# End stage of an AdaLN block: loads split over two queues, reciprocal root by ScalarE's square root and one correction, and six of sixteen tiles normalised on VectorE

**Profile.** One profiled execution on the slowest core, in us unless ns is written; L12 is line 12 of the kernel. 1 busy time (PEld: TensorE's weight loads), 2 busy tenths in 40 slices (PEclk: granted clock), 3 DMA queues, 4 the chain that ended last, 5 costly groups with the idle time before them and its releaser, 6 DMA issues.

```text
span 458.6 us, 8285 instructions
## 1 busy us (share of the span) xinstructions
PE 373.8 (82%) x2653; PEld 323.1 (70%) x2653; DVE 355.7 (78%) x1370; ACT 267.0 (58%) x814; POOL 193.1 (42%) x211
## 2 busy tenths in 40 slices
PE   2678999999999999999999999988266467999300
PEld 0557889998998998998998998877164334888300
DVE  3767898899989989999989889976576673566176
ACT  1448798887887887877887886873010002443004
POOL 3028775833632642652553444442100017774500
PEclk9679999999999999999999999999759959999855
DMA  9894000000000000000000000000099006440053
GB/s 189 275 326 95 1 1 1 2 1 1 1 2 1 1 2 1 1 1 1 1 2 1 1 1 2 1 1 2 16 289 294 1 4 50 48 29 19 2 181 91
DMA packets 34298, 22.27 MB, mean 49 GB/s; under 512 B 15528, under 2 KB 31288, under 8 KB 34128
## 3 DMA queue, kind: packets, MB, share of 16 engines
q1 hardware_dynamic: 32016, 19.89, 16.1%
q0 software_dynamic: 1280, 1.67, 4.1%
q10 hardware_dynamic: 960, 0.20, 0.2%
HBM read 17.16 MB, written 5.57 MB: 50 GB/s over the span
## 4 chain that ended last, share of the span: by engine, by line
PE 47%; DVE 26%; ACT 15%; issue 5%; DMA 4%; SPq 1%; POOL 1%; POOLq 0%; ACTq 0%; DVEq 0%
PE banks L706 10%; PE banks L708 9%; PE banks L707 9%; ACT S L576 7%; PE banks L747 5%; PE banks L920 5%; ACT pT L589 4%; PE banks L908 4%; DVE kT L1079 4%; DVE pT L1079 3%; ACT u_r L601 3%; DVE S L1074 2%; DMA xr<-in_L_attn_x_dram 2%; PE banks L867 2%; DVE nw L959 2%
## 5 line engine op out<-in xcount | busy, mean ns | idle before, releaser
L484 POOL TENSOR_TENSOR S<-S,rowinv 128x512 f32<-128x512 f32 x64 | 93.8, 1468 | 131.9 <-DVE rowinv L1101 131.8
L576 ACT ACTIVATE S<-S,rowmin 128x128 f32<-128x128 f32 (+1 forms) x256 | 113.7, 448 | 39.2 <-DVE rowmin L1074 39.2
L1074 DVE CUSTOM_DVE_ANT_0 S<-banks,bias_sb 128x128 f32<-128x128 f32 (+1 forms) x256 | 75.9, 352 | 17.0 <-PE banks L708 16.9
L1079 DVE TENSOR_TENSOR pT<-banks,pT 128x512 fp32r<-128x512 f32 x96 | 65.6, 684 | 6.4 <-ACT pT L589 5.0
L747 PE MATMUL banks<-ident,S 128*128 128x128 f32 x384 | 57.6, 272 | 2.3 <-DVE pT L1079 1.6
L589 ACT ACTIVATE pT<-banks 128x512 fp32r<-128x512 f32 x96 | 56.2, 585 | 3.5 <-PE banks L747 3.5
L647 ACT ACTIVATE gT<-banks,b_sb 128x320 f32<-128x320 f32 x32 | 16.9, 527 | 68.3 <-PE banks L908 68.0
L576 ACT ACTIVATION_READ_ACCUMULATOR S<-S,rowmin 128x1 f32 x256 | 49.1, 192 | 0.0
L706 PE MATMUL banks<-pT,h_r 128*128 128x512 f32 (+1 forms) x128 | 43.9, 343 | 4.9 <-DVE pT L1079 2.8
L747 PEld LDWEIGHTS banks<-ident,S 128*128 128x128 f32 x384 | 44.2, 139 | 3.6 <-DVE pT L1079 2.3
L1079 DVE TENSOR_TENSOR kT<-banks,kT 128x512 fp32r<-128x512 f32 x64 | 42.8, 684 | 4.1 <-ACT kT L617 3.9
(11 more groups left out here) (218 smaller groups left out, 874.8 us busy)
## 6 DMA issues: line engine op xcount, KB each, us to landing
mod<-mod_dram SPq DMA_DIRECT2D x1, 2304.0 KB, 10.5
bias_sb<-band_dram SPq DMA_DIRECT2D x1, 2048.0 KB, 10.4
w_sb<-in_L_ffn_W_dram SPq DMA_DIRECT2D x1, 2048.0 KB, 13.5
y_got<-ye_dram SPq DMA_DIRECT2D x4, 512.0 KB, 5.5
ye_dram<-zeros SPq DMA_DIRECT2D x1, 1024.0 KB, 13.7
h_dram<-hn SPq DMA_DIRECT2D x1, 1024.0 KB, 7.2
ye_dram<-hn SPq DMA_DIRECT2D x1, 1024.0 KB, 9.4
out_dram<-out_sb SPq DMA_DIRECT2D x4, 256.0 KB, 2.3
```

Of the source, the lines that this page charges most:

```text
L484: t_(part, part, rowinv[:, r, HG * k:HG * k + HG].unsqueeze(2) .to_broadcast([P, HG, hi - lo]), op=ALU.mult).then_inc(normed, 1)
L576: nc.scalar.activation(part, part, ACT.Exp, scale=-1.0, bias=rowmin[:, r, k:k + 1], accum_out=rowsum[:, r, k:k + 1]).then_inc(expd, 1)
L1074: v.tensor_tensor_reduce(out=dst, in0=src, in1=row, scale=-1.0, scalar=3e38, op0=ALU.add, op1=ALU.min, accum_out=rowmin[:, r, col:col + 1] ...
L1079: return v.tensor_tensor(dst, src, high.bitcast(f32), op=ALU.subtract)
```

**Starting point.**

| what | us |
|---|---|
| median of three runs | 460.67 |
| the profiled execution: its own time | 460.33 |
| its span in the trace | 458.6 |
| DVE busy | 355.7 (78% of the span) |
| ACT busy | 267.0 (58%) |
| PE busy | 373.8 (82%) |
| last scattered write issued on GpSimd's queue | 432.33 |
| first load of the end stage issued | 434.47 |
| end of the last DVE operation (455.16 + 0.69) | 455.85 |

**Reference program.**

```python
mod = (silu(c) @ wmod)                         # six modulation vectors per batch entry
h = layernorm(x) * (1 + ca) + sa
x = x + ga * attention(h)                      # 16 heads, relative bias, causal
h = layernorm(x) * (1 + cb) + sb
# mixture of experts: router, top 2 of 8, capacity 320, experts with gelu
out = zeros.at[tok].add(y * gate)              # every token gets up to two expert rows
out = out.reshape(8, 256, 128) + h
x = x + gb * (layernorm(out) * gamma + beta)   # the stage of this change
```

**Modification.** Five loads take the place of four, of 2, 4, 4, 4 and 2 tiles; three are issued by SP and two by ACT. The statistics of a chunk are merged after the addition of the next chunk. ACT takes the square root of var + eps for all sixteen tiles; DVE takes its reciprocal and does one Newton step. For six tiles (12 to 15, then 10 and 11) DVE computes (h - mean) * ggb in one operation per tile, before the reciprocal root is known, and (that) * rstd + xr in a second one. The other ten tiles go through ACT and the two wide operations as before. The results stand in `hn`, not in `out_sb`. ACT uses its square root once, on a constant, ahead of its loads.

```diff
-    CHUNKS = ((0, 4), (4, 8), (8, 12), (12, 16))
-    ON_ACT = 3
-    OUT_ORDER = (0, 3, 1, 2)
+    CHUNKS = ((8, 10), (0, 4), (4, 8), (12, 16), (10, 12))
+    NORM_ACT, NORM_DVE = (1, 2, 0), (3, 4)
+    ACT_TILES = slice(0, 10)
...
+        def load_rows(queue, s):
+            lo, hi = CHUNKS[s]
+            queue.dma_start(y_got[:, lo:hi, :, :], by_token[:, lo:hi, :, :]).then_inc(ld_y[s], 16)
...
             sp.wait_ge(y_sent, 16 * PAIR * E // 2)
-            for s, (lo, hi) in enumerate(CHUNKS):
-                sp.dma_start(y_got[:, lo:hi, :, :], by_token[:, lo:hi, :, :]).then_inc(ld_y[s], 16)
+            for s in (0, 2, 4):
+                load_rows(sp, s)
...
-            for count, s in enumerate(OUT_ORDER):
+            for count, s in enumerate(NORM_DVE + NORM_ACT):
...
-            for s, (lo, hi) in enumerate(CHUNKS[:ON_ACT]):
-                act.wait_ge(fin_stats, 1)
-                for t in range(lo, hi):
+            nc.scalar.activation(root_of_one[:, :], ident[:, 0:1], ACT.Sqrt)
+            act.wait_ge(y_sent, 16 * PAIR * E // 2)
+            for s in (1, 3):
+                load_rows(act, s)
+
+            act.wait_ge(fin_var, 1)
+            nc.scalar.activation(nwt[:, 2, :], nwt[:, 0, :], ACT.Sqrt).then_inc(fin_root, 1)
+            act.wait_ge(fin_stats, 1)
+            for s in NORM_ACT:
+                for t in range(*CHUNKS[s]):
                     nc.scalar.activation(hn[:, t, :], hn[:, t, :], ACT.Identity, scale=rstd[:, t:t + 1],
                                          bias=rv[:, SPARE, t:t + 1]).then_inc(fin_norm, 1)
...
+            def merged(s):
+                dve.wait_ge(fin_stat, s + 1)
+                for t in range(*CHUNKS[s]):
+                    last = v.bn_aggr(mv[:, t, :], stats[:, t, :])
+                last.then_inc(fin_main, 1)
+
             for s, (lo, hi) in enumerate(CHUNKS):
                 dve.wait_ge(ld_y[s], 16)
                 v.tensor_tensor(hn[:, lo:hi, :], y_got[:, lo:hi, 0, :], y_got[:, lo:hi, 1, :], op=ALU.add
-                                ).then_inc(fin_main, 1)
-                dve.wait_ge(fin_main, s + 1)
+                                ).then_inc(fin_sum, 1)
+                if s >= 1:
+                    merged(s - 1)
+                dve.wait_ge(fin_sum, s + 1)
                 for t in range(lo, hi):
                     last = v.bn_stats(stats[:, t, :], hn[:, t, :])
-            last.then_inc(fin_main, 1)
-            dve.wait_ge(fin_main, len(CHUNKS) + 1)
-            for t in range(NT):
-                last = v.bn_aggr(mv[:, t, :], stats[:, t, :])
-            last.then_inc(fin_main, 1)
-            dve.wait_ge(fin_main, len(CHUNKS) + 2)
-            for j in range(RSQRT_STEPS):
-                rsqrt_step(j, rstd[:, :], nwt[:, 1, :], nwt[:, 2, :], nwt[:, 0, :], mv[:, :, 1]).then_inc(fin_chain, 1)
-                dve.wait_ge(fin_chain, j + 1)
-            v.scalar_tensor_tensor(rv[:, SPARE, :], mv[:, :, 0], -1.0, rstd[:, :], op0=ALU.mult, op1=ALU.mult
-                                   ).then_inc(fin_stats, 1)
-            for t in range(*CHUNKS[ON_ACT]):
-                last = v.tensor_scalar(hn[:, t, :], hn[:, t, :], mv[:, t, 0:1], rstd[:, t:t + 1],
-                                       op0=ALU.subtract, op1=ALU.mult)
-            last.then_inc(last_norm, 1)
+                last.then_inc(fin_stat, 1)
+
+            def centre(s):
+                dve.wait_ge(fin_main, s + 1)
+                for t in range(*CHUNKS[s]):
+                    last = v.scalar_tensor_tensor(hn[:, t, :], hn[:, t, :], mv[:, t, 0:1], ggb[:, t // TPB, :],
+                                                  op0=ALU.subtract, op1=ALU.mult)
+                last.then_inc(centred, 1)
...
+            centre(NORM_DVE[0])
+            merged(len(CHUNKS) - 1)
+            dve.wait_ge(fin_main, len(CHUNKS))
+            var, z, a = nwt[:, 0, :], nwt[:, 1, :], nwt[:, 2, :]
+            v.tensor_scalar(var, mv[:, :, 1], EPS, None, op0=ALU.add).then_inc(fin_var, 1)
+            centre(NORM_DVE[1])
+            dve.wait_ge(fin_root, 1)
+            v.reciprocal(z, a).then_inc(fin_chain, 1)
...
+            v.tensor_tensor(a, z, z, op=ALU.mult).then_inc(fin_chain, 1)
...
+            v.scalar_tensor_tensor(a, a, -0.5, var, op0=ALU.mult, op1=ALU.mult).then_inc(fin_chain, 1)
...
+            v.scalar_tensor_tensor(rstd[:, :], a, 1.5, z, op0=ALU.add, op1=ALU.mult).then_inc(fin_chain, 1)
...
+            v.scalar_tensor_tensor(rv[:, SPARE, ACT_TILES], mv[:, ACT_TILES, 0], -1.0, rstd[:, ACT_TILES],
+                                   op0=ALU.mult, op1=ALU.mult).then_inc(fin_stats, 1)
+            dve.wait_ge(centred, len(NORM_DVE))
+            for s in NORM_DVE:
+                for t in range(*CHUNKS[s]):
+                    last = v.scalar_tensor_tensor(hn[:, t, :], hn[:, t, :], rstd[:, t:t + 1], xr[:, t, :],
+                                                  op0=ALU.mult, op1=ALU.add)
+                last.then_inc(out_made, 1)
...
-            for count, s in enumerate(OUT_ORDER):
-                to_output(dve, s, (last_norm, 1) if s == ON_ACT else (fin_norm, CHUNKS[s][1]), count + 1)
+            for count, s in enumerate(NORM_ACT):
+                normed_ += CHUNKS[s][1] - CHUNKS[s][0]
+                to_output(dve, s, (fin_norm, normed_), count + 1)
```

More of the change, by code:

```diff
@@ L97, in adaln_attention_moe_kernel @@
         zeros = sb("zeros", [P, C])
+        root_of_one = sb("root_of_one", [P, 1])
         rt = sb("rt", [P, 11, NT, E])
@@ L192, in adaln_attention_moe_kernel @@
         y_sb = sb("y_sb", [P, E // 2, PAIR, C])
-        out_sb = sb("out_sb", [P, NT, C])
         b2_bc = sb("b2_bc", [P, E, C])
@@ L243, in adaln_attention_moe_kernel @@
         ld_y = [sem(f"ld_y{s}") for s in range(len(CHUNKS))]
-        ggb_made, xg_made, fin_main, fin_chain, fin_stats, fin_norm, scaled = (
-            sem(n) for n in ("ggb_made", "xg_made", "fin_main", "fin_chain", "fin_stats",
-                             "fin_norm", "scaled"))
+        ggb_made, xg_made, fin_sum, fin_stat, fin_main = (
+            sem(n) for n in ("ggb_made", "xg_made", "fin_sum", "fin_stat", "fin_main"))
+        fin_var, fin_root, fin_chain, fin_stats, fin_norm, centred, scaled = (
+            sem(n) for n in ("fin_var", "fin_root", "fin_chain", "fin_stats", "fin_norm", "centred", "scaled"))
         x_ready, x_copied = sem("x_ready"), sem("x_copied")
@@ L251, in adaln_attention_moe_kernel @@
         out_made, st_out = sem("out_made"), sem("st_out")
-        last_norm = sem("last_norm")
         block = ctx.enter_context(nc.Block())
@@ L274, in adaln_attention_moe_kernel @@
         STEPS = GROUPS + 2 * NHG + 1
+        by_token = ye_dram.rearrange("(t p k) n -> p t k n", p=P, k=2)
+        def load_rows(queue, s):
+            lo, hi = CHUNKS[s]
+            queue.dma_start(y_got[:, lo:hi, :, :], by_token[:, lo:hi, :, :]).then_inc(ld_y[s], 16)
         def to_output(dve, s, normed_, count):
@@ L283, in to_output @@
             dve.wait_ge(scaled, count)
-            nc.vector.tensor_tensor(out_sb[:, lo:hi, :], hn[:, lo:hi, :], xr[:, lo:hi, :], op=ALU.add
+            nc.vector.tensor_tensor(hn[:, lo:hi, :], hn[:, lo:hi, :], xr[:, lo:hi, :], op=ALU.add
                                     ).then_inc(out_made, 1)
@@ L383, in _ @@
             sp.wait_ge(zero_set, 1)
-            by_token = ye_dram.rearrange("(t p k) n -> p t k n", p=P, k=2)
             sp.dma_start(by_token[:, :, 1, :], zeros[:, :].unsqueeze(1).to_broadcast([P, NT, C])).then_inc(st_ye, 16)
@@ L401, in _ @@
             sp.wait_ge(y_sent, 16 * PAIR * E // 2)
-            for s, (lo, hi) in enumerate(CHUNKS):
-                sp.dma_start(y_got[:, lo:hi, :, :], by_token[:, lo:hi, :, :]).then_inc(ld_y[s], 16)
+            for s in (0, 2, 4):
+                load_rows(sp, s)
             out_tiles = out.rearrange("b (t p) n -> p (b t) n", p=P)
-            for count, s in enumerate(OUT_ORDER):
+            for count, s in enumerate(NORM_DVE + NORM_ACT):
                 lo, hi = CHUNKS[s]
                 sp.wait_ge(out_made, count + 1)
-                sp.dma_start(out_tiles[:, lo:hi, :], out_sb[:, lo:hi, :]).then_inc(st_out, 16)
+                sp.dma_start(out_tiles[:, lo:hi, :], hn[:, lo:hi, :]).then_inc(st_out, 16)
             sp.wait_ge(st_out, 16 * len(CHUNKS))
@@ new lines, in _ @@
+            centre(NORM_DVE[1])
+            dve.wait_ge(fin_root, 1)
+            v.reciprocal(z, a).then_inc(fin_chain, 1)
+            dve.wait_ge(fin_chain, 1)
+            v.tensor_tensor(a, z, z, op=ALU.mult).then_inc(fin_chain, 1)
+            dve.wait_ge(fin_chain, 2)
+            v.scalar_tensor_tensor(a, a, -0.5, var, op0=ALU.mult, op1=ALU.mult).then_inc(fin_chain, 1)
+            dve.wait_ge(fin_chain, 3)
+            v.scalar_tensor_tensor(rstd[:, :], a, 1.5, z, op0=ALU.add, op1=ALU.mult).then_inc(fin_chain, 1)
@@ new lines, in _ @@
+            dve.wait_ge(fin_chain, 4)
```

(6 more changed lines are left out.)

**Predicted.** VectorE was taken to bound the end stage. The terms -1.8 - 0.2 + 0.1 + 0.3 + 0.5 gave -1.1 us; the forecast was 459.4 us, allowing a little for a later first chunk, range 458.2 to 460.4.

**After the run.** Change in run time: -0.51%.

The changed kernel takes 458.98 us, the median of 13 runs, against 460.67 us; the ratio is 0.9949, 95% interval 0.9930 to 0.9968. That is 1.5 to 3.2 us less. The ratio is not the quotient of the two medians, which differ by 1.69 us (0.37%); 0.9949 stands for 2.3 us. The prediction was 459.4 us.

What follows compares the result with a forecast made beforehand.

Steps and rivals of the forecast that it cites:

- VectorE bounds the stage from the first landing on: End stage, from the first landed load at 438.4 us: VectorE bounds it, 17.45 us with only 0.8 idle.
- Up to rstd little is saved; the gain of 1.8 us is behind it, in six tiles finished in one operation each: Behind rstd to the last operation: 5.4 us instead of 7.2, 1.8 less; VectorE finishes six tiles in 1.75 us.
- The new stretch from merge to rv is as long as the old, 3.0 us for 2.9: Merge to ScalarE's start: fourteen small operations, 2.9 us, become 0.2 + 1.75 (six centrings) + 1.05, about 3.0 us.
- Five chunks and split merges add 0.3 us: Chunk statistics and merges on VectorE: five chunks and split merges cost some 0.3 us of overhead.
- The small first chunk lands no sooner, and VectorE then waits 0.5 us: Start of the loads: small chunk lands hardly before 438.4 us; VectorE takes 0.9 us, then waits about 0.5 for the second.
- Two queues share the same engines: Loads of the end stage: two queues share the same engines at about 350 GB/s, so half of what moves is ScalarE's chunk.
- The last store is half as large, perhaps 0.2 us less: End of the stage, after VectorE's last operation: the last store, 2.75 us before, is half as large, perhaps 0.2 us less.
- The feared table reload between root and normalising: ScalarE after the root: function-table reload, one of two strongest ways to not faster, giving about 460.9 us; no separate chance.

**Why the prediction was right in its time and wrong about where the gain sits.**

The prediction gave 459.4 us, faster by over 0.2% at 0.70; the measured median is 458.98, within its range of 458.2 to 460.4. It put the saving at 1.1 us by its sum and at 1.3 us by its forecast; the timed one is 1.69 us by the medians and 2.3 by the ratio, with an interval from 1.5 to 3.2 us. So the time lay in the range, but the saving was forecast too small. The step from the sum to the forecast is unsound too: a first chunk that lands later would put the time above the sum's 459.6 us, not at 459.4. The stage, from the first load's issue to the end of the span, is 2.46 us shorter in the traces (24.13 to 21.67).

**The main cause is the shorter reciprocal root.** Thirteen dependent VectorE operations of 0.21 us became one addition, a 0.22 us square root on ScalarE, and four small operations on VectorE. The addition, of eps to the variance, is called var below, and rv is the last small operation before the normalising. With the old thirteen put back into the changed kernel, the loads and the fused tiles kept, the stage grew by 1.89 us to 23.56 and the time was 0.9983 of the kernel before instead of 0.9949. With the root alone put into the kernel before, the stage fell by 1.53 us to 22.60, and the time was 0.9977 (0.9955 to 1.0000). With everything kept but the fused tiles, the stage of the changed kernel grew by 0.5 us, and the timing showed no difference (0.9947 for 0.9949).

Point by point:

- *VectorE bounds the stage from the first landing on.* Right from the third chunk on, 3.7 us after the first landing; until there the loads bound it in the changed kernel, with 1.16 us of waits. Behind it the 1.80 us that the old chain costs more there came out in the stage in full when it was put back.
- *Up to rstd little is saved; the gain of 1.8 us is behind it, in six tiles finished in one operation each.* The differences of the two traces are as forecast (5.47 us behind rv for 7.21, so -1.74). The reading was wrong, and this is the step that misplaced the gain. The centring, (h - mean) * ggb for six tiles, 1.56 us of work, had been moved ahead of rv, into the room that the shorter root made, and the prediction then credited the tail behind rv. With the fusing undone the tail grew by 1.64 us, while 1.04 us of centring left the stretch ahead of the root and gave back 0.82 (the rest had filled a gap before the last merge), and the other 0.5 us, which had lain in the wait for the root, gave back 0.14. Per tile in a row, two fused operations cost 0.26 us each; the old way costs 0.26 and about 0.33 for the two wide ones. Fusing saves some 0.07 us a tile, 0.4 us for six, and fills the 0.28 us of waiting for the root and the 0.22 us before the last merge; part of that goes in new waits for ScalarE's tiles, as the third addition to the end of the span is 0.63 us shorter.
- *The new stretch from merge to rv is as long as the old, 3.0 us for 2.9.* Measured 2.75 for 2.92: four tiles of centring 1.04, then 1.71. The term was +0.1 and came to -0.17; var to reciprocal took 0.60 us, against 0.46 us without the two centrings between.
- *Five chunks and split merges add 0.3 us.* This step failed. From the first addition to the last merge, less waits (1.16) and centring (1.04), VectorE took 9.28 - 2.20 = 7.08 us (440.24 to 449.52), against 7.32 before (438.40 to 445.72). Without the fused tiles, and so without centring in the stretch, it took 8.29 - 0.99 = 7.30 us (437.98 to 446.27): about as before, so that 0.2 us of the saving comes only with the centring that fills the gap before the last merge. What offsets the extra chunk is read from the traces; no run took the split merges out by themselves. With the merge between them, an addition no longer stands right ahead of the statistics that wait for it: a chunk of four took 1.51 us before (439.92 to 441.43), and 1.63 us now (445.61 to 447.24), of which 0.29 is the merge of four tiles, so 1.34 without it.
- *The small first chunk lands no sooner, and VectorE then waits 0.5 us.* The first half failed: the chunk landed 1.12 us sooner (2.81 us after the issue, for 3.93). The prediction had it held up by ScalarE's chunk, but with ScalarE's loads moved to SP's queue it landed after 2.70 us, nearly the same. The wait for the second chunk was 0.54 us, as forecast; a second wait, 0.62 us for the third chunk, was not foreseen. The net is +0.04, where +0.5 was booked: the early start is given back while VectorE waits for the loads behind it. With the first chunk of four tiles on one queue the landing was 1.09 us later, the waits were gone, and the stage was 21.28 us, against 21.51 with the small one first.
- *Two queues share the same engines.* Right: all loads on one queue gave 21.51 us against 21.67, within the 0.2 us by which three kernels with equal loads scatter. The Trainium skill, page "DMA: Bandwidth & Descriptors", section "Queues, rings and completion order", says that SP's and ScalarE's queues are rings on the same sixteen DMA engines; by that rule a second queue adds no bandwidth, and 21.51 us for 21.67 agrees.
- *The last store is half as large, perhaps 0.2 us less.* Measured 0.35 (2.75 to 2.40).

The sum as predicted was -1.8 - 0.2 + 0.1 + 0.3 + 0.5 = -1.1. Measured, term by term: -1.74 - 0.35 - 0.17 - 0.24 + 0.04 = -2.46. Three terms that were booked as costs of 0.9 us together came to -0.37: 1.3 us in all. The 2.46 us come from one trace of each kernel and lie within the timed 1.5 to 3.2 us.

The feared table reload between root and normalising did not come. In the changed kernel ScalarE's table load, 1.28 us, lies in its idle time, and its identity operations start right behind rv with no further load. With the early square root of a constant left out, the load still went ahead of ScalarE's wait and var to rv stayed at 1.68 us. The Trainium skill, page "ScalarE: Activation LUTs", section "What ACT_TABLE_LOAD costs", states about 1283 ns for the load itself, and the trace agrees with its 1.28 us. The Trainium skill, same page, section "Table sets: the hidden batching unit", says that cheap functions such as identity are in every set, which fits the missing reload.

**What to carry to other kernels.**

A gain belongs to the work that was removed, not to the stretch in which the gap opens: when one part of a change moves work forward into room that another part made, undo each part by itself before crediting either. A chain of small dependent operations costs its fixed 0.21 us a link on the engine that bounds the stage; an idle engine that does the main step in one operation, with its table loaded in its own idle time, brought 1.5 to 1.9 us here, where fusing wide operations brought 0.5 to 0.6. And a first load that landed 1.1 us sooner gained nothing here, since the engine then waited as long for the loads behind it: look for the new wait.

**What the runs showed that was not expected.**

- A first load of 256 KB (two tiles), with four more loads behind it, landed 2.70 to 2.88 us after its issue in five kernels, one of 512 KB, with three or four behind it, 3.79 to 3.93 us after it in three. The waits that follow the small one were 0.99 to 1.38 us.
- Merging the statistics of four tiles between an addition and its statistics did not cost more than merging sixteen tiles at the end: 7.30 us of VectorE up to the last merge, for 7.32, and 7.08 where centring fills the gap before the last merge.
- The first expert's matmuls met a granted clock of 0.58 in the profiled execution of the changed kernel, and 1.00 in that of the kernel before, with the same code ahead of them: 1.7 us, as much as the medians differ by. Single executions of the changed kernel spread from 457.6 to 461.1 us.
